# Class tile inside the retrieval's pipeline, and a reordered selection in the feed-forward part

## What was changed

The class tile becomes step -1 of the one pipeline (four steps fewer). In the feed-forward part unit 3 is normalised by VectorE instead of GpSimd, which makes the marks at that place; three of the selection's eleven sums go to the bank of the results' second half; "spots" moves from before chunk 7 of unit 2 to behind unit 3's transposes; and the base rows of units 1 to 4, one between each two chunks before, now stand together behind `base`.

```diff
         def order(eng, step, extra=None):
-            for s in range(1 + LAGS):
-                step(0, CLS, s, 1, None, s % 4)
-            for s in range(2 * LAGS):
-                step(1, 0, s, NPAIR, 0, s % 4)
+            for s in range(-1, 2 * LAGS):
+                step(1, s, NPAIR, 0, s % 4)
...
         def live(s, lag, n):
-            return not isinstance(s, int) or 0 <= s - lag < n
+            return not isinstance(s, int) or -1 <= s - lag < n
+        def is_cls(t):
+            return isinstance(t, int) and t < 0
+        def tile_of(t):
+            return CLS if is_cls(t) else t
...
-                        if isinstance(s, int) and s == 0:
-                            after(pool, o_ready, no)
-                            if b is not None:
-                                pool.wait_ge(cls_kept, 2)
-                        elif not (isinstance(s, int) and s < 3):
-                            pool.wait_ge(o_ready, no - 2)
+                        after(pool, o_ready, no - 2)
+                        if isinstance(s, int) and s == 3:
+                            pool.wait_ge(cls_kept, 2)
...
-        JOBS = {..., (2, 1): 9, (2, 7): 10}
+        MARKED = 3
+        JOBS = {..., (2, 1): 9, (2, FC): 10}
+        SECOND = (1, 6, 10)
+        def bank_of(k):
+            return ps_y[1] if k in SECOND else ps_t0
...
# GpSimd
                 for u in range(UNITS):
-                    if u + 1 < UNITS:
-                        normalise(u + 1, 1 - u % 2)
-                    if u == 2:
+                    if u + 1 == MARKED:
                         for e in range(2):
                             route_marks(nc, pool, g, f, e)
+                    elif u + 1 < UNITS:
+                        normalise(u + 1, 1 - u % 2)
...
# VectorE
-                        route((u, c + 1))
+                        if c + 1 < FC:
+                            route((u, c + 1))
                         low_hid(u, c)
                         if exists(u + 1):
                             if c == 0:
                                 scale(u + 1)
                                 base_factors(u + 1)
+                                if u + 1 == MARKED:
+                                    normalise(u + 1, 1 - m)
                     if exists(u + 1):
                         low_xt(u + 1)
+                        route((u, FC))
                         weigh(u + 1, 1 - m)
...
# ScalarE
-                        elif u <= TPB // FC:
-                            add_base(nc, act, g, f, (u - 1) * FC + c)
                     high_hid(u, FC - 1)
                     if exists(u + 1):
                         high_xt(u + 1)
                         base(u + 1, 1 - m)
+                    if 1 <= u <= TPB // FC:
+                        for c in range(FC):
+                            add_base(nc, act, g, f, (u - 1) * FC + c)
                     if exists(u + 2):
                         deviation(u + 2)
...
# TensorE
                 def turn(u):
                     pe.wait_ge(xn_ready, u + 1)
                     after(pe, xt_split, u)
-                    after(pe, f["sums_read"], jobs_until(u - 1))
+                    after(pe, f["sums_read"], sums_until(u - 1, False))
...
                     if exists(u + 1):
                         turn(u + 1)
+                    route((u, FC))
                     for c in range(HC):
                         after(pe, res_ready, (u - 1) * HC + c + 1)
+                        if c == 1:
+                            after(pe, f["sums_read"], sums_until(u, True))
```

More of the change, by code:

```diff
@@ L995, in order @@
         def order(eng, step, extra=None):
-            for s in range(1 + LAGS):
-                step(0, CLS, s, 1, None, s % 4)
-            for s in range(2 * LAGS):
-                step(1, 0, s, NPAIR, 0, s % 4)
+            for s in range(-1, 2 * LAGS):
+                step(1, s, NPAIR, 0, s % 4)
             with eng.Fori(2 * LAGS // 4, TPB // 4) as r:
                 for i in range(4):
-                    step(1, 0, r * 4 + i, NPAIR, 0, i)
+                    step(1, r * 4 + i, NPAIR, 0, i)
             for s in range(TPB, NPAIR + LAGS):
-                step(1, 0, s, NPAIR, 1 if s < NPAIR else B, s % 4)
+                step(1, s, NPAIR, 1 if s < NPAIR else B, s % 4)
                 if extra:
@@ L1012, in cls_state @@
         def cls_state(s, b):
-            return b is not None and isinstance(s, int) and s < NPAIR and s % TPB == 2
+            return isinstance(s, int) and 0 <= s < NPAIR and s % TPB == 2
         def live(s, lag, n):
-            return not isinstance(s, int) or 0 <= s - lag < n
-        def two_before(no, t):
-            return no if isinstance(t, int) and t == 0 else no - 1
+            return not isinstance(s, int) or -1 <= s - lag < n
[3 more added lines that the diff above has]
+            return CLS if is_cls(t) else t
         with nc.Block() as block:
@@ L1061, in wide, with step @@
                     return column.unsqueeze(2).to_broadcast([P, 2, KF // 2])
-                def step(n0, t0, s, n, b, q):
+                def step(n0, s, n, b, q):
                     if live(s, 0, n):
-                        no, t = n0 + s, t0 + s
+                        no, t = n0 + s, tile_of(s)
                         tile = trig[:, bass.ds(t, 1), :, :].rearrange("p a c f -> p (a c) f")
-                        pos = post[:, bass.ds(TPB if b is None else s - b * TPB, 1), :, :].rearrange("p a c f -> p (a c f)")
-                        if isinstance(s, int) and s == 0:
-                            after(pool, o_ready, no)
-                            if b is not None:
-                                pool.wait_ge(cls_kept, 2)
-                        elif not (isinstance(s, int) and s < 3):
-                            pool.wait_ge(o_ready, no - 2)
+                        pos = post[:, bass.ds(TPB if is_cls(s) else s - b * TPB, 1), :, :].rearrange("p a c f -> p (a c f)")
+                        after(pool, o_ready, no - 2)
+                        if isinstance(s, int) and s == 3:
+                            pool.wait_ge(cls_kept, 2)
                         fk = kq[:, q, 0, 0:KF].rearrange("p (c f) -> p c f", c=2)
@@ L1101, in _ @@
             def _(pe):
-                job = route_tensor(nc, pe, g, f, g["bank"][7])
+                job = route_tensor(nc, pe, g, f, lambda k: g["bank"][7])
                 def route(s):
@@ L1131, in step @@
                         no, t = n0 + s - 2, s - 2
-                        v = V[:, bass.ds((t0 + t) * DIM, DIM)]
+                        v = V[:, bass.ds(tile_of(t) * DIM, DIM)]
                         pe.wait_ge(masked_ready, no + 1)
-                        after(pe, y_ready, two_before(no, t))
+                        after(pe, y_ready, no - 1)
                         nc.tensor.matmul(ps_o[m][:, 0:DIM], masked[:, m, :], v, start=True, stop=False)
-                        if b is not None:
+                        if not is_cls(t):
                             pe.wait_ge(state_copied, states(t, b))
-                        nc.tensor.matmul(ps_o[m][:, 0:DIM], kq_t[:, m, 1, :], st[:, m if b is not None else 1, :],
+                        nc.tensor.matmul(ps_o[m][:, 0:DIM], kq_t[:, m, 1, :], st[:, m, :],
                                          start=False, stop=True).then_inc(o_ready, 1)
-                        if b is not None:
+                        if not is_cls(t):
                             nc.tensor.matmul(ps_state[0:LT, 0:DIM], kq[:, (q - 2) % 4, 0, 0:LT], v, start=False, stop=False,
@@ L1176, in step @@
                         act.wait_ge(kqt_ready, no + 1)
-                        after(act, o_ready, two_before(no, s))
+                        after(act, o_ready, no - 1)
                         nc.scalar.activation(kq_t[:, m, :, :], ps_kq[:, 0:2 * P].rearrange("p (c n) -> p c n", c=2), ACT.Copy).then_inc(kqt_copied, 1)
@@ L1181, in step @@
                         act.wait_ge(o_ready, no + 1)
-                        after(act, yt_ready, two_before(no, t))
-                        after(act, raw_done, two_before(no, t))
+                        after(act, yt_ready, no - 1)
+                        after(act, raw_done, no - 1)
                         nc.scalar.activation(y[:, m, :], ps_o[m][:, 0:DIM], ACT.Copy).then_inc(y_ready, 1)
-                        if b is not None:
+                        if not is_cls(t):
                             act.wait_ge(state_ready, states(t, b) + 1)
@@ L1190, in step @@
                         act.wait_ge(agg_done, no + 1)
-                        after(act, rstd_done, two_before(no, t))
+                        after(act, rstd_done, no - 1)
                         nc.scalar.activation(ln_std[:, 1 - m:2 - m], ln_agg[:, 1 - m, 1:2], ACT.Sqrt, bias=g["eps"][:, :]).then_inc(std_done, 1)
                         act.wait_ge(yt_ready, no + 1)
-                        after(act, w_ready, two_before(no, t))
+                        after(act, w_ready, no - 1)
```

(71 more changed lines are left out.)

## What the kernel has to compute

```python
h = tokenizer(x)                                   # (2, 4096, 256)
h = concatenate([cls_tok, h], axis=1)              # (2, 4097, 256)
# layer 0
n = layernorm(h)
h = h + attn(n)      # retrieval: causal linear attention with a running state (cumsum),
                     # then layernorm over 256, then @ out_w + out_b
n = layernorm(h)
weights = n @ wr + br                              # one number a token
_, idx = top_k(weights, s // 2); sel_idx = idx[:, :k - 1]
sel = n[sel_idx]
y = (gelu(sel @ w1 + b1) @ w2 + b2) * weights[sel_idx]     # 256 -> 1024 -> 256
h = h + (zeros_like(n).at[sel_idx].set(y) + n)
```

## The kernel as it stood

| what | value |
|---|---|
| median of 3 runs | 1084.26 us (1083.99 to 1086.33) |
| the profiled execution's own time | 1081.95 us |
| its span, mean granted TensorE clock | 1080.2 us, 0.963 |
| TensorE busy | 994.9 us (92%) |
| VectorE, ScalarE, GpSimd busy | 743.3, 624.2, 534.1 us |
| retrieval, first transposes of two steps at full clock | 653.55 and 656.38 us: a step is 2.83 us |
| retrieval, 629 to 639 us | TensorE busy 5.69 of 10 us, granted clock 0.50 |
| retrieval, 639 to 651 us | TensorE busy 11.02 of 12 us, granted clock 0.56 |
| unit 0's normalising on VectorE | 1.39 us |
| transposes of units 0 to 3 | at 850.6, 872.2, 899.3 and 934.5 us |
| 923 to 931 us | TensorE busy 0.78 of 8 us, granted clock 0.69 |
| 931 to 935 us | TensorE busy 4.00 of 4 us, granted clock 0.50 |
| start of unit 3's first matmuls with w1 | 948.3 us |
| same point of two units with base rows | 951.14 and 976.10 us: 24.96 us apart |
| same point of two units without | 1009.42 and 1033.47 us: 24.05 us apart |

### Profiler output for the unedited kernel

The page is one execution under the profiler, slowest core; times in us unless marked ns, Lnnn a source line. Parts: engine busy times, 40 slices in busy tenths (PEclk is TensorE's granted clock), DMA queues, the critical chain, the costliest instruction groups (busy, mean ns, idle before and its releaser), DMA issues. The chain is left out here.

```text
span 1080.2 us, 29595 instructions
## 1 busy us (share of the span) xinstructions
PE 994.9 (92%) x10661; PEld 870.3 (81%) x10661; DVE 743.3 (69%) x2085; ACT 624.2 (58%) x1571; POOL 534.1 (49%) x870
## 2 busy tenths in 40 slices
PE   6899999999869999999999859999998599799996
PEld 5678888888659999999999738888887488688885
DVE  6999999999736866666666635666887787644442
ACT  5667777777644455555554535555655466566651
POOL 4678888888762222222222123433565345655531
PEclk9999999999989999999999859999999799899998
DMA  7111101110000000000000000113312222122100
GB/s 213 32 32 32 29 29 29 29 33 13 3 2 2 2 0 0 0 0 0 0 0 1 1 12 21 58 39 118 118 40 79 78 80 79 59 84 83 45 25 19
DMA packets 44227, 41.01 MB, mean 38 GB/s; under 512 B 4948, under 2 KB 41464, under 8 KB 44152
## 3 DMA queue, kind: packets, MB, share of 16 engines
q1 hardware_dynamic: 41080, 31.63, 9.1%
q0 software_dynamic: 3072, 8.39, 2.5%
HBM read 19.04 MB, written 20.98 MB: 37 GB/s over the span
## 5 line engine op out<-in xcount | busy, mean ns | idle before, releaser
L751 ACT ACTIVATE hid<-bank,enc_b 128x256 f32<-128x256 f32 (+1 forms) x231 | 109.3, 473 | 58.6 <-PE bank L90 58.6
L88 PE MATMUL bank<-xn_t,enc_w 128*128 128x256 f32 (+1 forms) x462 | 132.8, 287 | 1.5 <-DVE xn_t L634 1.5
L90 PE MATMUL bank<-xn_t,enc_w 128*128 128x256 f32 (+1 forms) x462 | 129.1, 279 | 0.0
L89 PE MATMUL bank<-xn_t,enc_w 128*128 128x256 f32 (+1 forms) x462 | 129.0, 279 | 0.0
L421 POOL TENSOR_TENSOR V<-V 128x512 f32<-128x512 f32 x64 | 82.8, 1293 | 56.1 <-DVE V L342 51.5
L712 POOL TENSOR_TENSOR e_agg<-e_agg,eps 128x2 f32<-128x2 f32 (+1 forms) x33 | 9.1, 275 | 198.2 <-DVE e_agg L619 198.2
L88 PEld LDWEIGHTS bank<-xn_t,enc_w 128*128 128x128 f32 x462 | 87.4, 189 | 7.4 <-issue 5.5
L464 ACT ACTIVATE V<-bank 64x128 f32<-64x128 f32 x256 | 69.5, 272 | 39.8 <-PE bank L301 34.0
L90 PEld LDWEIGHTS bank<-xn_t,enc_w 128*128 128x128 f32 x462 | 87.6, 190 | 0.0
L89 PEld LDWEIGHTS bank<-xn_t,enc_w 128*128 128x128 f32 x462 | 87.4, 189 | 0.0
L1078 POOL TENSOR_TENSOR kq<-trig,gg 128x40 f32<-128x40 f32 (+1 forms) x65 | 18.5, 284 | 120.6 <-PE bank L1138 105.5
(11 more groups left out here) (324 smaller groups left out, 3335.4 us busy)
## 6 DMA issues: line engine op xcount, KB each, us to landing
V<-in_x_t SPq DMA_DIRECT2D x64, 128.0 KB, 2.2
rows<-h SPq DMA_DIRECT2D x16, 512.0 KB, 2.8
out<-h SPq DMA_DIRECT2D x16, 512.0 KB
ffn_raw<-in_ffn_w SPq DMA_DIRECT2D x2, 1024.0 KB, 7.7
th<-in_enc_w SPq DMA_DIRECT2D x1, 896.0 KB, 6.3
V<-in_qkv_w SPq DMA_DIRECT2D x3, 256.0 KB, 3.9
r_h<-rows,idx POOLq DMA_INDIRECT x32, 2.9
out<-f_res,idx POOLq DMA_INDIRECT x32, 2.4
```

The lines of the kernel that those rows point to most:

```text
L88: nc.tensor.matmul(out, lhs[HI], rhs[HI], start=start, stop=False)
L89: nc.tensor.matmul(out, lhs[HI], rhs[LO], start=False, stop=False)
L90: return nc.tensor.matmul(out, lhs[LO], rhs[HI], start=False, stop=stop)
L751: nc.scalar.activation(hid[:, c, 0:n], ring[c % RING][:, 0:n], ACT.Gelu, bias=b1[:, c:c + 1]).then_inc(gelu_done, 1)
```

## A guess before measuring

TensorE was taken to bound the kernel where the change acts, with hold-ups removed but no matmul. The terms 5 + 8 + 1.3 + 2.2 - 0.5 = 16 us gave 1084.3 - 16 = 1068.3 us, range 1064 to 1073.5.

## Measured

Change in run time: -1.6%.

The changed kernel takes 1066.52 us (median of four runs, 1065.43 to 1069.4) against 1084.58 us (1083.99 to 1086.33) of the kernel before on the same chip: the ratio is 0.9835, with a 95% interval of 0.9811 to 0.9859. That is 18.1 us less. The two profiled spans are 1080.2 and 1063.6 us, 16.6 us apart. The profiled execution of the kernel before took 1081.95 us, less than its median; what follows explains the 16.6 us, and the other 1.5 us of the medians stay unexplained.

What follows compares the result with a forecast made beforehand.

Steps and rivals of the forecast that it cites:

- The retrieval: Start of the retrieval: the class tile's 8.2 us lead becomes one more pipeline step of 2.83 us; 5 us gained.
- Unit 2: Feed-forward unit 2: marks start earlier, VectorE normalises, output matmuls end near 940 instead of 948.3 us; 8 us gained.
- late gather: Feed-forward part: the late gather for unit 4 costs about half a microsecond, 0.5 us in the sum.
- The chain: Unit 2: marks end near 920, VectorE normalises in 1.4 us, its last row comparison ends near 927; TensorE waits about 1.5.
- The second bank: Ahead of two turns of the feed-forward part: 3.4 us of waiting go, but VectorE gives only 1.3 us back.
- Base rows: Moved into ScalarE's gap: 1.8 us gained in units 3 and 4, some tenths in unit 1; 2.2 us in the sum.
- eight base rows that hold up the next unit's activations: Slower case: 3 us held up in four units, other losses eat the rest, 1086 us; chance of slower 0.02.

## Review

### Why the prediction was right, and where its terms were off

**The outcome.** 16 us were forecast, 1068.3 us in a range of 1064 to 1073.5; measured were 18.1 us and 1066.52 us. Between the two profiles it is 16.6 us. The main cause is that TensorE, the busiest engine, waits less and runs less at the half clock, in two places. The feed-forward part, from unit 0's transposes to the last result, fell from 219.31 to 209.33 us; 7.4 of these 10.0 us are idle time of TensorE. The start of the retrieval became 7.2 us shorter; only 1.3 us of that are idle time, and 5.9 are busy time of the same number of matmuls, at a mean granted clock of 0.97 instead of 0.95. With the retrieval of before put back alone the kernel took 1073.8 us, and its feed-forward part was still 209.31 us long: the two shares add.

**The retrieval: the direction was right, the size too small, and the clock was left out.** The forecast was the class tile's lead of 8.2 us less one full step of 2.83, about 5 us, with the fill at the half clock as before. In the pair of profiles it is 7.2 us. Where the pipeline is still filling, one more tile costs less than a full step: the distance from the class tile's first transpose to tile 0's fell from 8.64 to 1.25 us, and from tile 0 to tile 5 it stayed 14.1 us (639.43 to 653.55 before, 632.69 to 646.84 after). That it stayed, though one more tile is in the pipeline, is the clock's doing: with the new order and a late rise of the clock it took 16.7 and 16.6 us. The granted clock in the windows of before and then of after:

```profile
640.00:644.00 4.00, 3.30 (x10) 1.97 (x10) 1.44 (x6) 1.12 (x3) 0.00 (x0) 0.50 0.01 3
644.00:648.00 4.00, 3.97 (x12) 2.88 (x12) 0.62 (x2) 1.06 (x4) 1.18 (x6) 0.50 0.00 0
```
```profile
640.00:644.00 4.00, 3.56 (x22) 2.94 (x21) 1.34 (x6) 3.77 (x11) 2.25 (x12) 1.00 0.00 0
644.00:648.00 4.00, 4.00 (x24) 3.49 (x23) 3.06 (x13) 1.78 (x7) 1.18 (x6) 1.00 0.03 9
```

TensorE was granted 1.2 GHz (0.50) up to about 649 us before, and 2.4 GHz from about 637 us after. But this isn't sure in every execution, and the forecast didn't have it. In two other profiles with the same new retrieval the clock rose at about 647 us only; the class tile to unit 0 then took 215.7 us, against 212.6 in the two profiles with the early rise. With the retrieval of before it was 218.8 and 219.8 us, with the rise at about 649 us. So the new order is worth 3.1 to 4.1 us where the clock rises late, and 6.3 to 7.2 where it rises early; the 5 us forecast lie between, and that the profiled pair shows 7.2 is in part luck. When matmuls were added to keep TensorE busy up to the class tile, the stretch took 218.3 us with the old order and 211.9 with the new one: an early clock gives the old order only 0.6 to 1.5 us, because TensorE, idle for most of the class tile's last lone steps (busy 0.56 of 2 us from 638 us on), is granted the half clock again for 10.2 us, through most of the fill. The new order had 3.4 us of half clock in its fill, so the 6.4 us between the two are the order and its clock together; no run here has both orders at the full clock throughout. The rule of the Trainium skill, "TensorE: Matmul & The Clock Gate", part 1, that the array's clock is gated by how busy TensorE has been of late, agrees with the fall within the class tile's lone steps.

**Unit 2: too large by about 2 us.** Forecast were 8 us, less 0.5 for a late gather. Measured are 6.8 us up to the output matmuls, of which 1.3 us are given back in the stretch behind, 5.5 in all. Told by the start of unit 3's first matmuls with w1, counted from unit 1's first output matmul, it is 48.04 us before and 42.56 after. The chain was as forecast: marks early, normalising on VectorE, spots waiting for VectorE's last row comparison. Two of its sizes were wrong. First, VectorE's work was taken at the durations it has alone. Beside GpSimd's marks (908.8 to 911.3 us) a small VectorE instruction of 128x4 took 0.85 us instead of 0.16 and the normalising 2.16 instead of 1.4, of which 1.19 us went to its first instruction, the one that began under the marks. TensorE waited 2.4 us where 1.5 were forecast. With unit 3's normalising back on GpSimd, and no marks running at that time, the 128x4 instruction took 0.16 us. The Trainium skill, "SBUF — State Buffer", section "SBUF: two separate sides", states that VectorE's second port and GpSimd's are one pair, held as an exclusive lock for a whole instruction; these rows fit that. Second, no clock was charged behind this wait. TensorE ran at the half clock again from 920.7 to 924.1 us: the first quarter of unit 2's output matmuls took 4.56 us (919.83 to 924.39) against 3.00 for the next one and 3.30 for the same quarter before. This 1.26 us is what the stretch behind gives back. Two of its matmuls, before and after the fall:

```profile
920.51 0.28 PE L89 MATMUL bank<-ffn_hl,ffn_hid 128*128 128x256 f32 x1
...
922.25 0.41 PE L89 MATMUL bank<-ffn_hl,ffn_hid 128*128 128x256 f32 x1
```

The gather for unit 4, for which 0.5 us were forecast as lost, was late (VectorE waited 6.2 us for it), but in the changed kernel's profile TensorE didn't wait for what hung on it (0.3 us in two other profiles).

**What carries unit 2.** Neither of the two moves, the normalising on VectorE and the spots' matmuls behind the transposes, is enough alone. With GpSimd normalising unit 3 again, ahead of the marks, the feed-forward part lost 2.8 us; with the spots' matmuls back ahead of chunk 7 it lost 3.3 us, as a chunk and the transposes then stand behind the wait instead of ahead of it.

**The second bank: right within what the runs can separate.** Three small sums of the selection were moved to another bank. The forecast was that 3.4 us of TensorE's waiting for sums ahead of two units' transposes go and 1.3 us remain as gain, because VectorE finishes its rounds and splits behind them. With two of the three sums back in the first bank TensorE waited 2.8 us for them again, and the way from unit 0's transposes to unit 2's output matmuls was 1.6 us longer. A part of that is the clock's: the half clock lasted 9.7 us behind unit 0's first transposes in that profile and 8.4 us in the changed kernel's. In the changed kernel the first quarter of unit 0's output matmuls takes 4.68 us (863.52 to 868.20) where it took 3.07: that is where VectorE holds TensorE up instead.

**Base rows: right.** For moving the base rows out from between the chunks 2.2 us were forecast, and with the rows back between the chunks the feed-forward part is 2.7 us longer, with units of 24.96 us again instead of 24.06. That length is one run's. The way in which the kernel might have ended slower, eight base rows that hold up the next unit's activations, didn't come: behind the eight rows (894.8 to 898.8 us for unit 1) ScalarE still waits 3.8 us for the next unit's first matmuls.

**A term that nobody forecast: the clock in unit 0.** The half clock lasted 10.7 us behind unit 0's first transposes before and 8.4 us after. Of the 2.9 us that unit 0 gained up to its outputs, 1.2 are busy time of the same matmuls, which goes with this, and 1.7 idle time. Over the seven profiles of kernels with the changed feed-forward part, whole or with one piece of it put back, it lasted 7.9 to 9.7 us, so it varies from one to the next, and a part of this 1.2 us may be luck.

The four shares of the feed-forward part, each measured by undoing it alone (2.7, 2.8, 3.3 and 1.6 us), sum to 10.4 against the 10.0 measured together. The sum of the forecast came out close because an error of -2 us in the retrieval met one of +2 us in unit 2; and the 18.1 us of the medians hold 1.5 us more than the profiles explain. So the number is closer than its terms.

### What to carry to other kernels

A sequential prologue in front of a software pipeline cost its whole latency here, 8.6 us, and left TensorE at the half clock while the pipeline filled; as step -1 of the pipeline it put tile 0 only 1.25 us back, and the whole was worth 3.1 to 7.2 us by when the clock rose. Matmuls added to keep TensorE busy ahead of such a prologue brought 0.6 to 1.5 us, as the clock fell again within it. When an engine has to wait for another, put all the work that doesn't depend on that wait ahead of it: a chunk and the transposes moved ahead of the spots' matmuls were worth 3.3 us. Work moved to VectorE is to be priced with what GpSimd does at that time, not at its length alone.

### What the hardware showed that was not expected

- The same code filled its pipeline in 15.4 us (two profiles) or 17.8 and 18.0 us (class tile to tile 5), by whether the granted clock rose at 637 to 638 or 647 to 648 us. In both profiles with the late rise the clock had also fallen later, near 620 us instead of 617 to 618. What decides it stays open.
- After a wait of 2.4 us (916.6 to 919.0 us) TensorE ran at half clock for 3.4 us, and this began only at 920.7 us, 1.7 us after its matmuls had started again.
- Beside VectorE's row comparisons GpSimd's normalising of four tiles took 9.9 and 10.9 us, and 4.9 to 6.0 us in other units.
